# The tail of a mixture layer: the sums of the expert rows on TensorE, and three of eight pieces finished on GpSimd

### What is the reference?

```python
def _L1_ffn_ref(x, router_w, w1, w2):
    ...
    h = jax.nn.silu(jnp.einsum('ech,ehf->ecf', buf, w1))
    out_buf = jnp.einsum('ecf,efh->ech', h, w2)
    pair_out = out_buf[flat_e, slot] * keep[:, None].astype(x.dtype)
    combined = jnp.sum(pair_out.reshape(N, K, H) * k_probs[..., None], axis=1)
    return combined.reshape(B, T, H) + x
...
xn = _layernorm(x, axis=-1)
s = _L1_attn_ref(xn, L1_attn_W, L1_attn_b, L1_attn_ln_w, L1_attn_ln_b)
g = _silu(_L1_ffn_ref(xn, L1_ffn_router_w, L1_ffn_w1, L1_ffn_w2))
x = x + s * g
return x
```

### What was edited?

TensorE adds the two picked planes and `last` of each piece by three f32 matmuls with the identity, into one of eight PSUM banks a piece; these take the place of VectorE's and GpSimd's additions. The loads of `picked` are waited for in two groups of four pieces instead of four of two. ScalarE reads the sum from PSUM and writes silu back there, or into SBUF for pieces 1, 3 and 5. VectorE finishes pieces 0, 2, 4, 6 and 7 as before; GpSimd finishes pieces 1, 3 and 5 with a multiplication and an addition, for which VectorE halves `s` of these pieces beforehand.

```diff
@@ -2199,6 +2201,13 @@
 
         def pieces(t):
             return t.rearrange("(n p t) d -> n p (t d)", p=P, t=TILES)
+
+        def piece_bank(n):
+            return hps[:, n, :] if n < XBANKS else (yps[:, 0, :], yps[:, 1, :], xps, ops)[n - XBANKS]
+
+        def added_before(n):
+            on_pool = sum(k in ON_POOL for k in range(n + 1))
+            return on_pool if n in ON_POOL else n + 1 - on_pool
 
         block = ctx.enter_context(nc.Block())
 
@@ -2219,13 +2228,13 @@
                 sp.wait_ge(put[b], put_by(b, E1 - 1))
             both = scratch["picked"].rearrange("(k n p t) d -> n p k (t d)", k=K1, p=P, t=TILES)
             for n in range(PIECES):
-                sp.dma_start(pick[n], both[n]).then_inc(pick_in[n // 2], 16)
+                sp.dma_start(pick[n], both[n]).then_inc(pick_in[n // OUTS], 16)
             for b in range(NB):
                 sp.wait_ge(put[b], put_by(b, E1))
             for n in range(PIECES):
                 sp.dma_start(kept["last"][:, n, :], pieces(scratch["last"])[n]).then_inc(last_in[n], 16)
             for n in range(PIECES):
-                sp.wait_ge(added, n + 1)
+                sp.wait_ge(added[n in ON_POOL], added_before(n))
                 sp.dma_start(pieces(io["out"])[n], done[n % OUTS][:]).then_inc(out[n % OUTS], 16)
             for j in range(OUTS):
                 sp.wait_ge(out[j], 16 * (PIECES // OUTS))
@@ -2246,11 +2255,16 @@
                     to = (pre.odd_last[:, D + E1 + e:D + E1 + e + 1] if last else pre.odd_to[:]).bitcast(I32)
                     pool.indirect_dma_start(plane, bass.IndirectOffsetOnAxis(to, 0), (odd_yrow_last if last else odd_yrow)[:], None,
                                             bounds_check=plane.shape[0] - 1, oob_is_err=False).then_inc(put[b], 16)
-            for n in range(PIECES):
-                pool.wait_ge(last_in[n], 16)
-                pool.wait_ge(base_done, n + 1)
-                pool.tensor_tensor(kept["last"][:, n, :], pick[n][:, 0, :], kept["last"][:, n, :], ALU.add
-                                   ).then_inc(sum_done, 1)
+            for j, n in enumerate(ON_POOL):
+                pool.wait_ge(g_done, n + 1)
+                pool.wait_ge(halved, j + 1)
+                pool.tensor_tensor(kept["last"][:, n, :], kept["last"][:, n, :], kept["s1"][:, n, :], ALU.mult
+                                   ).then_inc(scaled_done[1], 1)
+                if n >= OUTS:
+                    pool.wait_ge(out[n % OUTS], 16 * (n // OUTS))
+                pool.wait_ge(scaled_done[1], j + 1)
+                pool.tensor_tensor(done[n % OUTS][:], kept["last"][:, n, :], kept["x1"][:, n, :], ALU.add
+                                   ).then_inc(added[1], 1)
 
 
         @block.scalar
@@ -2296,9 +2310,8 @@
             result_out(ALL - 1)
             for n in range(PIECES):
                 act.wait_ge(sum_done, n + 1)
-                if n >= XBANKS:
-                    act.wait_ge(added, n - XBANKS + 1)
-                act.activation(hps[:, n % XBANKS, :], kept["last"][:, n, :], ACT.Silu).then_inc(g_done, 1)
+                into = kept["last"][:, n, :] if n in ON_POOL else piece_bank(n)
+                act.activation(into, piece_bank(n), ACT.Silu).then_inc(g_done, 1)
 
 
         @block.tensor
@@ -2375,6 +2388,19 @@
             for g in range(FC * ALL - XLAG, FC * ALL):
                 down(g)
             result_turned(ALL - 1)
+            pe.wait_ge(lo_done, FC * ALL)
+            for n in range(PIECES):
+                pe.wait_ge(pick_in[n // OUTS], OUTS * 16)
+                if n == XBANKS + 2:
+                    pe.wait_ge(xl_done, ALL)
+                if n == XBANKS + 3:
+                    pe.wait_ge(row_done, rowed(ALL - 1))
+                for k in range(K1):
+                    pe.matmul(piece_bank(n), ident[:], pick[n][:, k, :], start=(k == 0), stop=False, skip_group_check=True)
+            for n in range(PIECES):
+                pe.wait_ge(last_in[n], 16)
+                pe.matmul(piece_bank(n), ident[:], kept["last"][:, n, :], start=False, stop=True, skip_group_check=True
+                          ).then_inc(sum_done, 1)
 
         @block.vector
         def _(dve):
@@ -2426,24 +2452,19 @@
                     result_rows(B - 2)
             result_rows(ALL - 2)
             result_rows(ALL - 1)
-            for n in range(PIECES):
-                dve.wait_ge(pick_in[n // 2], 2 * 16)
-                dve.tensor_tensor(pick[n][:, 0, :], pick[n][:, 0, :], pick[n][:, 1, :], ALU.add).then_inc(base_done, 1)
-            for n in range(PIECES):
-                if n == 0:
-                    dve.wait_ge(kept_in, 2 * 16)
+            dve.wait_ge(kept_in, 2 * 16)
+            for n in ON_POOL:
+                dve.tensor_scalar(kept["s1"][:, n, :], kept["s1"][:, n, :], 0.5, None, ALU.mult).then_inc(halved, 1)
+            mine = [n for n in range(PIECES) if n not in ON_POOL]
+            for j, n in enumerate(mine):
                 dve.wait_ge(g_done, n + 1)
-                bank = hps[:, n % XBANKS, :]
-                dve.tensor_tensor(bank, bank, kept["s1"][:, n, :], ALU.mult).then_inc(scaled_done, 1)
+                bank = piece_bank(n)
+                dve.tensor_tensor(bank, bank, kept["s1"][:, n, :], ALU.mult).then_inc(scaled_done[0], 1)
                 if n >= OUTS:
                     dve.wait_ge(out[n % OUTS], 16 * (n // OUTS))
-                dve.wait_ge(scaled_done, n + 1)
+                dve.wait_ge(scaled_done[0], j + 1)
                 dve.scalar_tensor_tensor(done[n % OUTS][:], bank, 0.5, kept["x1"][:, n, :], ALU.mult, ALU.add
-                                         ).then_inc(added, 1)
-
-
-
-
+                                         ).then_inc(added[0], 1)
 
 
 def build_program(nc, io):
```

### Where does the old version spend its time?

One profiled execution on the slowest core, in us unless ns is written; L12 is line 12 of the kernel. 1 busy time (PEld: TensorE's weight loads), 2 busy tenths in 40 slices (PEclk: granted clock), 3 DMA queues, 4 the chain that ended last, 5 costly groups with the idle time before them and its releaser, 6 DMA issues. The chain is left out here.

```text
span 1112.3 us, 18401 instructions
## 1 busy us (share of the span) xinstructions
PE 994.1 (89%) x5066; PEld 426.7 (38%) x5066; DVE 832.6 (75%) x1592; ACT 776.4 (70%) x1533; POOL 639.1 (57%) x775
## 2 busy tenths in 40 slices
PE   4699999999999999979999999999999987889860
PEld 3123333333333332224354444445444354545530
DVE  5598888897889889868776767777677774565545
ACT  1067777776677777767788888888888666677741
POOL 6435545363546343356668788787878650545465
PEclk9999999999999999989999999999999997989995
DMA  2553836041404130389978887877887327112036
GB/s 57 93 94 102 186 103 135 19 84 34 69 15 86 27 65 8 107 260 250 247 195 224 230 224 187 235 205 203 220 229 203 88 93 245 55 52 89 27 106 236
DMA packets 100965, 149.72 MB, mean 135 GB/s; under 512 B 17287, under 2 KB 70252, under 8 KB 100424
## 3 DMA queue, kind: packets, MB, share of 16 engines
q1 hardware_dynamic: 95656, 139.59, 48.3%
q0 software_dynamic: 4672, 8.93, 2.7%
q10 hardware_dynamic: 544, 0.13, 0.2%
HBM read 109.41 MB, written 39.99 MB: 134 GB/s over the span
## 5 line engine op out<-in xcount | busy, mean ns | idle before, releaser
L836 ACT ACTIVATE a_probs<-a_score 128x512 f32<-128x512 f32 x512 | 291.8, 598 | 118.1 <-PE a_score L915 111.2
L1008 DVE TENSOR_REDUCE a_mx<-a_mxps 128x2 f32<-128x1024 f32 x256 | 306.6, 1211 | 51.2 <-PE a_mxps L906 45.4
L1621 POOL TENSOR_TENSOR m_hidl<-m_hid,m_hidh 128x512 f16<-128x512 f32 x203 | 234.2, 1168 | 69.9 <-ACT m_hidh L1695 62.0
L1712 ACT ACTIVATE m_h<-m_h 128x512 f32<-128x512 f32 (+1 forms) x264 | 153.9, 583 | 52.6 <-PE m_h L1840 48.0
L1936 DVE TENSOR_TENSOR m_hid<-m_h,p_gates 128x512 f32<-128x512 f32 x196 | 134.1, 688 | 60.9 <-ACT m_h L1712 53.7
L927 PE MATMUL p_pair<-a_probs,a_vst 128*32 128x512 f32 x1024 | 137.9, 611 | 0.0
L1695 ACT ACTIVATE m_hidh<-m_hid 128x512 f16<-128x512 f32 x203 | 126.4, 623 | 9.8 <-DVE m_hid L1936 9.4
L1808 PE MATMUL m_y<-m_hidh,p_wdh 128*128 128x512 f16 (+1 forms) x264 | 100.3, 380 | 8.6 <-POOL m_hidl L1621 5.7
L2242 POOL DMA_INDIRECT t_picked<-e_yrow,p_rows x60 | 59.6, 993 | 83.1 <-DVE e_yrow L2408 67.8
L915 PE MATMUL a_score<-a_qstack,a_kstack 128*128 128x512 f16 x256 | 97.5, 386 | 5.5 <-ACT a_probs L836 3.3
L915 PE MATMUL a_score<-p_gates,p_raw 128*128 128x512 f16 x256 | 99.1, 389 | 2.6 <-ACT a_probs L836 0.9
(11 more groups left out here) (380 smaller groups left out, 1937.9 us busy)
## 6 DMA issues: line engine op xcount, KB each, us to landing
p_gates<-t_cw SPq DMA_DIRECT2D x256, 256.0 KB
t_slots<-p_blank SPq DMA_DIRECT2D x8, 720.0 KB
t_qparts<-a_qparts SPq DMA_DIRECT2D x32, 128.0 KB
t_picked<-p_blank SPq DMA_DIRECT2D x8, 512.0 KB
p_raw<-up SPq DMA_DIRECT2D x8, 512.0 KB, 4.5
p_raw<-down SPq DMA_DIRECT2D x8, 512.0 KB, 5.4
p_rows<-t_slots SPq DMA_DIRECT2D x5, 720.0 KB
a_xin<-x SPq DMA_DIRECT2D x8, 256.0 KB, 4.8
```

What stands on the lines that cost most here:

```text
L836: act.activation(probs[:, kt % 2, g, :], score[:, g % 2, :], ACT.Exp, scale=SCALE / (QS * QS)).then_inc(exp_done, 1)
L1008: dve.tensor_reduce(mx[ahead % 2][:, j // 2, g:g + 2], mxps[:, j % 2, :, :], AX.X, ALU.max).then_inc(mx_done, 1)
L1621: pool.tensor_tensor(hidl[0:r0, k % r, :], hid[0:r0, k % r, :], hidh[0:r0, k % r, :], ALU.subtract).then_inc(lo_done[0], 1)
L1712: act.activation(h, h, ACT.Silu, scale=1.0 / WS).then_inc(silu_done, 1)
```

### How fast was the old version?

| what | value |
|---|---|
| time, median of 3 runs | 1113.49 us (1111.68 to 1114.03) |
| the profiled execution's own time | 1114.04 us |
| its span in the profile | 1112.3 us |
| busy over the span: TensorE, VectorE, ScalarE, GpSimd | 89%, 75%, 70%, 57% |
| last matmul of the span starts | 1082.30 us |
| last scatter (L2247) starts | 1090.63 us |
| loads of `last` are issued | from 1092.66 us, over 3.65 us |
| the eight stores are issued | from 1098.90 us, over 9.94 us |

### What was expected?

VectorE was taken to set the end; with GpSimd last instead, the last store goes at 1106.0 or 1108.1 against 1108.5, 2.5 or 0.4 us less, plus at most half a microsecond: 1112.0 us, range 1109.8 to 1114.0.

### Did it help?

The edit cost 0.58% of the run time.

The kernel became slower: 1119.44 us, median of 39 runs (1113.02 to 1126.29), against 1113.49 us before (39 runs, 1107.24 to 1119.67). The ratio is 1.0058, with a 95% interval of 1.0046 to 1.0070. The profiled execution has a span of 1123.9 us (1112.3 before). Single executions scatter by several us here, and much of it arises ahead of the tail: the first picked load is issued at 1080.62 us in this trace and at 1076.64 in that of before, though nothing ahead of it was changed. So the tail is measured from that load: to the end of the span 43.3 us after (1123.9 - 1080.62), 35.7 before (1112.3 - 1076.64), 7.6 more in this pair of traces.

The account below looks back on a forecast made before the run.

Parts of the forecast that it names:

- the price of an f32 matmul: TensorE's sums in the tail: 0.52 us per 128x512 f32 matmul at full clock, from sixteen taking 8.3 us; 1.04 at half.
- where that queue starts: TensorE before the first sum: only eight pick matmuls left after the last picked pieces land at 1090.95, ending 1095.2 or 1097.3.
- The clock: TensorE's clock at 0.50 after idling: pick matmuls end about 1097.3 us if it rises half way, against 1095.2 at full clock.
- The slower outcome that the prediction named: TensorE stays at half clock: sixteen matmuls take 16.6 us, time 1114.8 us; chance of slower by over 0.2%: 0.11.
- The division: Finishing in the tail: VectorE's five pieces 6.9 us instead of 11.0; GpSimd's three some 8 us, so GpSimd becomes last.
- the last store and a fixed closing: End of the span: the 3.8 us after VectorE's last operation are the last store and the closing wait.
- The small side gain: Scatters beside VectorE's picked sums, one taking 2.76 us: without those sums, half a microsecond at most is gained.

### Why was the prediction wrong?

The prediction was 1112.0 us, a slight gain; the kernel took 1119.44, a loss of 6 us.

**Main cause: TensorE's queue of f32 matmuls ahead of the first sum.** In the trace of the changed kernel, TensorE works from 1089.84 to 1106.5 us on the picked planes, 32 records of 0.43 us at full clock and up to 0.86 at half, before it sums the first piece with `last`. The first silu comes 27.0 us after the first picked load is issued, against 20.1 before. With the planes added by VectorE again, so that 8 of the 24 matmuls were gone and TensorE waited for those additions, and the rest of the change kept, that distance was 20.3 us and the kernel took 1114.18 us.

**The step that failed first: the price of an f32 matmul.** The prediction took 0.52 us at full clock, from a group of 16 rows of this shape that were busy for 8.3 us. But the profile counts two records for one f32 matmul, as the 48 new records for 24 new matmuls show, so that group held eight matmuls. One matmul is 0.86 us from start to start; an f16 matmul of the same shape was 0.216 (28 in 6.04 us at a granted clock of 1.00). The Trainium skill, FP8 and Floating Point Precision, section TensorE Precision Notes, counts four passes through the array for true FP32; four times 0.216 is 0.86 us, an estimate from that page and the f16 row. The trace agrees (0.86). So the eight pick matmuls that the prediction had between the last landing and the first sum cost 6.9 us at full clock and not 4.2, 2.7 more.

**The second: where that queue starts.** The prediction let the first eight pick matmuls be done when the last picked pieces landed, 14.3 us after the first load was issued (1090.95 against 1076.64 us before), and counted eight more and a first sum behind that: 19.1 us to the first silu at full clock, 21.2 with the clock back half way. But TensorE waits for four loads together, so it starts 9.2 us after the first load was issued, at half clock, and all sixteen pick matmuls stood in a row. The 27.0 us are these 9.2, then 13.7 for sixteen matmuls at 0.86, 3.0 more for half clock, and 1.1 for the first sum. When the loads were awaited in twos, TensorE started 5.2 us after the first one and the first silu came 4.2 us earlier, in a kernel of 1117.94 us.

**The clock was seen, and was the smaller part.** The prediction had it at half after idling and up again on the way, at a cost of 2.1 us. It stood at 0.50 when the matmuls began and at 1.00 from 1096 us on. The Trainium skill, TensorE: Matmul & The Clock Gate, section What's actually happening, gives the same two levels, 1.2 GHz for an idle and 2.4 for a busy array. Half clock cost 3.0 us in this trace, and 1.8 and 2.2 in those of two kernels with the same queue. With useless f16 matmuls in the wait, the granted clock stayed at 1.00; they held up the start by 1.0 us, the first silu came 2.0 us earlier in the trace, and the kernel took 1120.91 us, not less. The slower outcome that the prediction named, half clock to the end, did not happen; most of the time was lost with the clock back at full.

**The division: right up to the last piece, wrong on the end.** The prediction had GpSimd take about 8 us for its six operations, as the last engine; it took 7.8 (1109.13 to 1116.94). VectorE ended 0.1 us behind it, as its last operation waited 0.6 us for an output buffer to be stored. The last piece was finished 9.45 us after the first silu, against 11.7 before. But the prediction took the 3.8 us from VectorE's last operation to the end as the last store and a fixed closing. They were that in neither kernel: GpSimd's closing drain ends 6.7 to 6.8 us behind its last instruction, and set the end in both (at 1112.0 and 1123.8 us, with all stores landed at 1110.7 and 1120.5). So the pieces on GpSimd cost more at the end than they save in the middle. With TensorE's sums kept and VectorE finishing all pieces, the last piece was finished 2.3 us later after the first silu, but the span ended 2.5 us behind that piece and not 6.9: 14.2 us after the first silu and not 16.3, and the kernel took 1118.37 us. With one GpSimd multiplication added behind VectorE's last piece of that kernel, read by nobody, it took 1125.57. With neither the planes on TensorE nor pieces on GpSimd it took 1111.99, which is not shown to be faster than before (ratio 0.9994, interval 0.9966 to 1.0022).

**The small side gain**, half a microsecond at most from GpSimd's scatters of the last table when VectorE no longer adds beside them, was there and had no worth. The last table's scatters, from the start of the first to the start of the last, took 13.5 us (1080.92 to 1094.42) against 14.8 before (1075.81 to 1090.63), 1.3 us less. But the first sum no longer waited for that table, only for TensorE.

In sum, of the 7.6 us by which the tail is longer in the traces, 6.9 lie ahead of the first silu and 0.7 behind it: 2.3 saved in finishing, 3.0 lost from the last finished piece to the end (3.8 us before, 6.9 after). The medians differ by 6.0 us. The 1.6 us between that and the two traces were not taken apart; two kernels with the same queue on TensorE had their first silu at 25.9 and 25.6 us and not 27.0, so the trace of the changed kernel may be a long one.

### What carries over to other kernels?

Before work is moved to an engine that idles, price it by the distance from start to start of that engine's own rows, and count how many records one instruction of the program leaves. Then look at where it stands in the queue: here the first sum with `last`, a late input, stood behind all the matmuls for `picked`, and waited for them (no run changed that order alone). At the end of a program, look at the closing rows of each engine and not only at the last store. In all six kernels in which GpSimd's last arithmetic stood in the tail, the program ended 7.0 us behind it, and all stores had landed before that.

### What did the runs show of the hardware?

- GpSimd's closing drain ended 6.7 to 6.8 us behind its last instruction in all eight kernels, whether that was a scatter (1085.63 to 1092.4 us, with none of its arithmetic in the tail) or an addition (1116.94 to 1123.8). One multiplication of 128x512 that nothing read, placed last, made the stretch from the first silu to the end 20.0 us instead of 14.2. Why it takes that long is not shown.
- The list of waits named TensorE's queue for SyncE's wait at the closing (3.4 us). TensorE's own drain had ended at 1113.6 us (a start at 1105.7 and 7.9 us); the engine that ended last was GpSimd.
- An f32 matmul of 128x512 leaves two records, each 0.43 us from start to start at a granted clock of 1.00 and 0.86 at 0.50, and a weight load of 190 ns (340 at 0.50) before each. An f16 matmul of that shape leaves one, 0.216 us from start to start at 1.00.
- A scatter issued while VectorE halved three pieces of 128x512 f32 within SBUF took 1.66 us in the changed kernel, where the others took 0.97 to 1.01, and 1.74 to 1.83 in three more kernels with those halvings; the three without them had none above 1.01 in that stretch.
